# A fourth weight buffer in the expert stage of a transformer layer on eight cores

## The chip, the cores and the metric

The kernel runs on the eight cores of one Trainium2 chip. Each core executes the same program on its own half of one of four sequences, and no core waits for another. The time of a run is the device time, in microseconds, of the slowest core. A profile shows one execution in detail.

## The reference

One pre-norm transformer layer over four sequences of 4096 tokens of width 2048: causal attention with 16 heads, then a mixture of eight experts (top two of eight per token) with shared expert weights beside it.

```python
x = x + attn(layernorm(x), W_qkv, b_qkv, W_out, b_out)
n = layernorm(x)
logits = n @ gate_w.T
topk_vals, topk_idx = top_k(logits, 2)
w = softmax(topk_vals)
comb = zeros((tokens, 8)).at[rows, topk_idx].add(w)
g = einsum('nh,ehm->enm', n, Wg)          # 8 experts, h = 2048, m = 512
u = einsum('nh,ehm->enm', n, Wu)
eo = einsum('enm,emh->enh', silu(g) * u, Wd)
y = einsum('ne,enh->nh', comb, eo)
y = y + silu(n @ sWg) * (n @ sWu) @ sWd   # shared, m = 1024
x = x + y
```

Every expert is computed for every token, and `comb` is zero where an expert was not chosen.

## The kernel before

A core owns 2048 tokens, 16 tiles of 128. Stages follow one another: projection of the queries, projection of keys and values over the whole sequence, attention, output projection with the second layer norm, and last the expert stage, which the change touches. Each stage begins behind a fence: `em.fence()` makes every later instruction wait until everything issued before has ended.

The code writes one list of instructions for each engine, in program order, and each engine works its list in order. `Res` objects record who last wrote and who has since read a buffer; `emit` and `dma` put the waits that follow from them ahead of the instruction, in the same list. The lists "y" (SyncE) and "g" (GpSimd) issue DMAs. So a DMA whose buffer is still being read holds up all DMAs behind it on its list.

The expert stage makes two passes (`pa`, L711) over eight token tiles each. A pass does this:

- It loads the eight normalized tiles `hnt_7` from `hn_s` on SyncE (L715, two buffers), transposes each in 16 matmuls (helper at L226), and copies the result to `hnf`.
- It sets `y_sb`, the float32 accumulator of the eight tiles, to zero on VectorE (L724).
- It computes the router (L729 to L764) for each tile.
- For each expert `e` it issues three weight loads on GpSimd, `wg`, `wu` and `wd`, each into one slot, and then runs over the tiles. `gut_part` does 16 matmuls with `wg` (L773, called g here) and 16 with `wu` (L779, called u), then the activation and the product `td_7`. `y_part` of the tile before does four groups of four matmuls with `wd` (L805), each added into `y_sb` by VectorE (L811). `tp_part` transposes `td_7`. After the last tile its own `y_part` follows alone.
- Four loads `swg`, `swu` (two halves each) follow with the matmuls L838 and L844, and two loads `swd` with L872.
- At its end it loads each tile of the residual `h_s` into `ht_7` (L885), adds it to `y_sb` on VectorE (L888), and stores the sum (L892). The first pass ends with a fence.

A slot is a buffer of 8192 bf16 values in each partition. The weights lie in memory as float32, `[128, 8192]` for each load, and are converted to bf16 in transit. A pass makes 30 such loads, numbered here 0 to 29: 3e, 3e+1 and 3e+2 for expert e, then `swg` 24, `swu` 25, `swg` 26, `swu` 27, `swd` 28 and 29. There are three slots, taken in turn by `load_slot` (L681): load n goes to the slot of load n-3 and waits on GpSimd until the last matmul that reads load n-3 has ended. The end of the pass has two `ht_7` buffers and one `ot_7`.

Of the kernel before, what the change touches and what calls it, by code (L numbers as in the profile page):

```python
# [7 lines left out]
F32 = mybir.dt.float32  # L8
BF16 = mybir.dt.bfloat16
# [120 lines left out]
H = 2048  # L130
# [9 lines left out]
def build_nc(S=4096, debug=False):  # L140
# [23 lines left out]
    out = d("out", [OWN, H], F32, "ExternalOutput")  # L164
# [5 lines left out]
    h_s = d("h_s", [nQT, 128, H], F32, SK)  # L170
# [6 lines left out]
    with contextlib.ExitStack() as top:  # L177
        E_ = top.enter_context
        sb = lambda n, shp, dt: E_(nc.sbuf_tensor(n, shp, dt))
        em = Emitter(nc, top)  # L180
# [20 lines left out]
                reads=[r_bqkv], writes=[r_sbq])  # L201
# [6 lines left out]
        for j4 in range(4):  # L208
            em.emit("v", lambda E, j4=j4: E.tensor_copy(ident512[:, j4 * 128:(j4 + 1) * 128],
                                                        ident_bf[:]),  # L210
                    reads=[r_ident], writes=[r_id512])
# [84 lines left out]
        for o in range(16):  # L296
            em.dma("g", lambda E, o=o: E.dma_start(out=wq8[o][:], in_=wqkv_t[o]),
                   writes=[r_wq8[o]])
        for n in range(nOQ):
# [4 lines left out]
            for o in range(16):  # L304
# [12 lines left out]
                    reads=[r_ps4[pj], r_sbq], writes=[r_qst[sj]])  # L317
                em.dma("y", lambda E, o=o, n=n, sj=sj: E.dma_start(
                    out=qf_s[o][:, n * 512:(n + 1) * 512], in_=qst[sj][:]),
                    reads=[r_qst[sj]], writes=[r_qfs[o]])  # L320
# [40 lines left out]
        for o in range(16, 48):  # L361
            em.dma("g", lambda E, o=o: E.dma_start(out=wkv[o - 16][:], in_=wqkv_t[o]),
                   writes=[r_wkv[o - 16]])
        for n in range(nSQ):
            rdt = [r_xnfr[tt % 8] for tt in range(n * 4, n * 4 + 4)]
            c0 = (n % 2) * 512
            for oo in range(32):
# [13 lines left out]
                    reads=[r_ps4[pj], r_bqkv], writes=[r_kst[sj]])  # L381
                if o < 32:
                    em.dma("y", lambda E, o=o, n=n, sj=sj: E.dma_start(
                        out=kf_s[o - 16][:, n * 512:(n + 1) * 512], in_=kst[sj][:]),
                        reads=[r_kst[sj]], writes=[r_kfs[o - 16]])
                else:
                    em.dma("y", lambda E, o=o, n=n, sj=sj: E.dma_start(
                        out=vf_s[o - 32][:, n * 512:(n + 1) * 512], in_=kst[sj][:]),
                        reads=[r_kst[sj]], writes=[r_vfs[o - 32]])
# [181 lines left out]
        if debug:  # L571
# [14 lines left out]
                reads=[r_boutf], writes=[r_boutbf])  # L586
# [12 lines left out]
        r_hs = [Res() for _ in range(nQT)]  # L599
        r_hns = [Res() for _ in range(nQT)]  # L600

        for i in range(16):
            em.dma("g", lambda E, i=i: E.dma_start(out=wout_sb[:, i * H:(i + 1) * H], in_=wout_t[i]),
                   writes=[r_wout[i]])

        for qt in range(nQT):
            k = qt % 2
            em.dma("y", lambda E, qt=qt, k=k: E.dma_start(out=xt_6[k][:],
                                                          in_=x_own[qt * 128:(qt + 1) * 128, :]),
                   writes=[r_xt6[k]])  # L610
            for oc in range(4):
# [9 lines left out]
                    for i in range(16)  # L621
                ]
                em.emit_group("t", fns,
                              reads=[r_ones, r_boutbf] +
                                    [r_afm[(i, qt)] for i in range(NH)] + r_wout,
                              writes=[r_ps4[pj]])
                em.emit("v", lambda E, oc=oc, k=k, pj=pj: E.tensor_add(
                    ht_6[k][:, oc * 512:(oc + 1) * 512], ps4[pj], xt_6[k][:, oc * 512:(oc + 1) * 512]),
                    reads=[r_ps4[pj], r_xt6[k]], writes=[r_ht6[k]])
            em.dma("y", lambda E, qt=qt, k=k: E.dma_start(out=h_s[qt], in_=ht_6[k][:]),  # L630
                   reads=[r_ht6[k]], writes=[r_hs[qt]])
            emit_ln(ht_6[k], r_ht6[k], hn_6[k], r_hn6[k], sm_6[k], r_sm6[k], bnb_6[k], r_bnb6[k])
            em.dma("y", lambda E, qt=qt, k=k: E.dma_start(out=hn_s[qt], in_=hn_6[k][:]),
                   reads=[r_hn6[k]], writes=[r_hns[qt]])
# [6 lines left out]
        sb7 = lambda n, shp, dt: p7.enter_context(nc.sbuf_tensor(n, shp, dt))  # L641
        TPP = nQT // 2
        hnf = sb7("hnf", [128, IC * TPP * 128], BF16)
        y_sb = sb7("y_sb", [128, TPP * H], F32)
        slot = [sb7(f"slot{j}", [128, 8192], BF16) for j in range(3)]
        gate_bf = sb7("gate_bf", [128, 128], BF16)
        comb = sb7("comb", [128, TPP * 8], F32)
        lgt = sb7("lgt", [128, 16], F32)
# [2 lines left out]
        td_7 = [sb7(f"td7_{k}", [128, 512], BF16) for k in range(2)]  # L651
        tdf_7 = [sb7(f"tdf7_{k}", [128, 512], BF16) for k in range(2)]
        tdfs = [sb7(f"tdfs_{k}", [128, TPP * 512], BF16) for k in range(2)]
        ht_7 = [sb7(f"ht7_{k}", [128, H], F32) for k in range(2)]
        hnt_7 = [sb7(f"hnt7_{k}", [128, H], BF16) for k in range(2)]
        r_hnt7 = [Res(), Res()]
        ot_7 = [sb7("ot7_0", [128, H], F32)]

        r_slot = [Res() for _ in range(3)]
        r_gate = Res()  # L660
        r_comb = Res()
        r_lgt = Res()
# [3 lines left out]
        r_tdf = [Res(), Res()]  # L666
        r_tdfs = [Res(), Res()]
        r_hnf = [Res() for _ in range(TPP)]
        r_ht7 = [Res(), Res()]
        r_ot7 = [Res()]  # L670
        r_y = Res()
        st_toks = []

# [5 lines left out]
        slot_rr = [0]  # L679

        def load_slot(fns, rds=()):  # L681
            j = slot_rr[0]
            slot_rr[0] = (j + 1) % 3
            em.dma("g", [
                (lambda E, fn=fn, j=j: fn(E, slot[j])) for fn in fns
            ], reads=list(rds), writes=[r_slot[j]])
            return j
# [23 lines left out]
        for pa in range(2):  # L711
            t0 = pa * TPP
            for t in range(TPP):
                kb = t % 2
                em.dma("y", lambda E, t=t, pa=pa, kb=kb: E.dma_start(  # L715
                    out=hnt_7[kb][:], in_=hn_s[pa * TPP + t]),
                    reads=[r_hns[pa * TPP + t]], writes=[r_hnt7[kb]])
# [9 lines left out]
            for t in range(TPP):  # L727
# [4 lines left out]
                    for i in range(IC)  # L732
                ], reads=[r_gate, r_hnf[t]], writes=[r_lgps])
                em.emit("v", lambda E: E.tensor_copy(lgt[:, 0:8], lg_ps[:, 0:8]),
                        reads=[r_lgps], writes=[r_lgt])
                em.emit("v", lambda E: E.reduce_max(sm7[:, 0:1], lgt[:, 0:8], axis=AX.X),
                        reads=[r_lgt], writes=[r_sm7])
                em.emit("v", lambda E: E.tensor_scalar(lgt[:, 8:16], lgt[:, 0:8], sm7[:, 0:1],
                                                       None, ALU.is_equal),
                        reads=[r_lgt, r_sm7], writes=[r_lgt])  # L740
# [5 lines left out]
                        reads=[r_comb], writes=[r_sm7])  # L746
                em.emit("v", lambda E: E.tensor_sub(sm7[:, 2:3], sm7[:, 1:2], sm7[:, 0:1]),
                        reads=[r_sm7], writes=[r_sm7])
                em.emit("s", lambda E: E.activation(sm7[:, 3:4], sm7[:, 2:3], AF.Exp,
                                                    bias=0.0, scale=1.0),  # L750
                        reads=[r_sm7], writes=[r_sm7])
                em.emit("v", lambda E: E.tensor_scalar(sm7[:, 4:5], sm7[:, 3:4], 1.0, None, ALU.add),
                        reads=[r_sm7], writes=[r_sm7])
                em.emit("v", lambda E: E.reciprocal(sm7[:, 5:6], sm7[:, 4:5]),
                        reads=[r_sm7], writes=[r_sm7])
                em.emit("v", lambda E: E.tensor_mul(sm7[:, 6:7], sm7[:, 3:4], sm7[:, 5:6]),
                        reads=[r_sm7], writes=[r_sm7])
# [8 lines left out]
                    reads=[r_lgt], writes=[r_comb])  # L766
# [49 lines left out]
            for e in range(NEXP):  # L816
                jg = load_slot(wg_loader(wg, e))
                ju = load_slot(wg_loader(wu, e))
                jd = load_slot(wd_loader(e))
                prev = None  # L820
                for t in range(TPP):
                    gut_part(t, e, jg, ju)
                    if prev is not None:
                        y_part(prev, jd)
                    tp_part(t)
                    prev = t
                y_part(prev, jd)

            for half in range(2):
# [3 lines left out]
                for t in range(TPP):  # L833
# [13 lines left out]
                        for i in range(IC)  # L847
                    ], reads=[r_slot[ju], r_hnf[t]], writes=[r_ups])
                    em.emit("s", lambda E, kb=kb, g_ps=g_ps: E.activation(sil_7[kb][:], g_ps[:], AF.Silu),
                            reads=[r_gps], writes=[r_sil[kb]])  # L850
                    em.emit("v", lambda E, kb=kb, u_ps=u_ps: E.tensor_mul(td_7[kb][:], sil_7[kb][:], u_ps[:]),
                            reads=[r_sil[kb], r_ups], writes=[r_td[kb]])
# [13 lines left out]
            for half in range(2):  # L866
                jd = load_slot(swd_loader(half))
                for t in range(TPP):
                    for oc in range(4):
# [11 lines left out]
                            reads=[r_yps[yj]], writes=[r_y])  # L881

            for t in range(TPP):
                k = t % 2
                em.dma("y", lambda E, t=t, pa=pa, k=k: E.dma_start(out=ht_7[k][:],  # L885
                                                                  in_=h_s[pa * TPP + t]),
                       reads=[r_hs[pa * TPP + t]], writes=[r_ht7[k]])
                em.emit("v", lambda E, t=t, k=k: E.tensor_add(  # L888
                    ot_7[0][:], y_sb[:, t * H:(t + 1) * H], ht_7[k][:]),
                    reads=[r_y, r_ht7[k]], writes=[r_ot7[0]])  # L890
                gt = pa * TPP + t
                st_toks.append(em.dma("y", lambda E, gt=gt: E.dma_start(  # L892
                    out=out[gt * 128:(gt + 1) * 128, :], in_=ot_7[0][:]),
                    reads=[r_ot7[0]]))
            if pa == 0:
                em.fence()

# [67 lines left out]
```

How the kernel before makes its waits and increments, by code:

```python
    def _wait(self, eng, tok):  # L48
        key, v = tok
        if self.known[eng].get(key, 0) >= v:
            return
        sem = self._sem(key)
        self.q[eng].append(lambda E, sem=sem, v=v: E.wait_ge(sem, v))
        self.known[eng][key] = v
# [21 lines left out]
    def emit(self, eng, fn, reads=(), writes=()):  # L76
        self._pre(eng, reads, writes)
        sem = self.esem[eng]
        self.q[eng].append(lambda E, fn=fn, sem=sem: fn(E).then_inc(sem, 1))
        self.ecnt[eng] += 1
        return self._post((eng, self.ecnt[eng]), reads, writes)
# [1 line left out]
    def emit_group(self, eng, fns, reads=(), writes=()):  # L83
        self._pre(eng, reads, writes)
        sem = self.esem[eng]
        for fn in fns[:-1]:
            self.q[eng].append(fn)
        self.q[eng].append(lambda E, fn=fns[-1], sem=sem: fn(E).then_inc(sem, 1))
        self.ecnt[eng] += 1
        return self._post((eng, self.ecnt[eng]), reads, writes)
# [1 line left out]
    def dma(self, qn, fns, reads=(), writes=()):  # L92
        if callable(fns):
            fns = [fns]
        lane = self.lrr[qn]
        self.lrr[qn] = (lane + 1) % self.lanes
        key = (qn, lane)
        sem = self.lsem[key]
        prev = self.lcnt[key]
        if prev > 0:
            self._wait(qn, (key, prev))
        self._pre(qn, reads, writes)
        for fn in fns:
            self.q[qn].append(lambda E, fn=fn, sem=sem: fn(E).then_inc(sem, 16))
        self.lcnt[key] = prev + 16 * len(fns)
        return self._post((key, self.lcnt[key]), reads, writes)
```

## Time and profile before

| | us |
|---|---|
| median of two runs (6299.86 and 6448.4) | 6374.13 |
| the profiled execution, its time | 6287.51 |
| its span on the slowest core (core 2) | 6286.0 |
| matmul busy time in the span (75%) | 4732.5 |
| VectorE busy time in the span (33%) | 2105.4 |
| ScalarE busy time in the span (24%) | 1525.2 |

The page gives busy times over the whole span. What a change to one stage is worth has to be read inside that stage: the expert stage takes the last third of the span, from about 3968 us on. In the timeline a row is a run of equal instructions: its start and its duration in us, the engine, the line, what it writes and reads, and in square brackets how long its engine had been idle and what ended that.

### The profile page before, as it was taken

The page shows a single profiled execution, that of the slowest core. Times are in us where ns is not written, and L with a number is a line of the kernel's source. Part 1 is how long each engine was busy: PE and PEld are TensorE (multiplying, and loading weights), DVE is VectorE, ACT ScalarE, POOL GpSimd, SP SyncE. Part 2 cuts the span into 40 slices and gives each one's busy share as a digit, 9 for nine tenths or more (in the row PEclk, how much of TensorE's full clock was granted, in tenths as well). Part 3 has the DMA queues.
Part 4 walks back from the last instruction along what each step waited for, and adds up shares of the span by engine and source line. Part 5 has one row for each costly group of instructions (what it writes and reads, how often), then busy time and mean ns, then how long its engine had stood idle before and what let it go on. Part 6 is the DMA issues. An engine that isn't in the chain of part 4 may idle for free.

```text
span 6286.0 us, 80410 instructions; the slowest of 8 cores (6235.5 to 6286.0 us)
## 1 busy us (share of the span) xinstructions
PE 4732.5 (75%) x23680; PEld 2166.1 (34%) x23680; DVE 2105.4 (33%) x4448; ACT 1525.2 (24%) x2532; POOL 85.8 (1%) x161
## 2 busy tenths in 40 slices
PE   4757788889667776677667759598988927989894
PEld 2323333434333333333333324233333413433341
DVE  2121111110455544555455514322222233223214
ACT  2222222221444444444444410100000101100010
POOL 0000000000000000000000000000000000000000
PEclk9878888999676767677767779699999968999997
DMA  5146111111100000000000044424233252133233
GB/s 136 63 114 139 61 56 57 57 57 39 62 24 18 18 18 34 18 18 18 28 18 11 1 111 168 118 42 80 47 75 67 55 158 57 41 81 62 59 68 114
DMA packets 95454, 387.24 MB, mean 62 GB/s; under 512 B 12865, under 2 KB 54081, under 8 KB 68417
## 3 DMA queue, kind: packets, MB, share of 16 engines
q0 software_dynamic: 22608, 176.24, 13.9%
q1 hardware_dynamic: 72434, 205.85, 9.4%
q8 instruction: 217, 3.56, 0.2%
q14 instruction: 195, 1.60, 0.1%
HBM read 457.61 MB, written 83.89 MB: 86 GB/s over the span
## 4 chain that ended last, share of the span: by engine, by line
PE 58%; DVE 14%; DMA 13%; ACT 8%; issue 6%; DVEq 1%; ACTq 0%; SPq 0%; POOL 0%; POOLq 0%
PE psA L371 7%; PE psB L371 7%; DVE cmax L468 6%; PE psC L773 6%; ACT pt L477 6%; DMA slot<-wu 5%; PE psA L805 4%; PE psD L779 4%; PE psB L779 4%; PE psC L546 3%; PE psA L462 3%; PE psD L546 3%; PE psB L462 2%; PE psT L226 2%; PE psA L307 2%
## 5 line engine op out<-in xcount | busy, mean ns | idle before, releaser
L462 PE MATMUL psA<-qf,kf 128*128 128x512 bf16 (+3 forms) x1280 | 542.9, 454 | 195.1 <-DVE cmax L468 87.6
L462 PE MATMUL psB<-qf,kf 128*128 128x512 bf16 (+3 forms) x1280 | 515.0, 433 | 151.5 <-DVE cmax L468 64.8
L805 PE MATMUL psA<-slot,tdf 128*128 128x512 bf16 x2048 | 483.6, 378 | 38.2 <-ACT tdf L231 16.7
L244 DVE BATCH_NORM_STATS2 bnb<-xt 128x6 f32<-128x512 f32 x208 | 144.2, 693 | 1074.7 <-DMA xt<-x_seq 821.7
L477 ACT ACTIVATE pt<-psA,biasap 128x512 bf16<-128x512 f32 (+3 forms) x640 | 402.3, 629 | 388.4 <-DVE psA L474 215.1
L773 PE MATMUL psC<-slot,hnf 128*128 128x512 bf16 x2048 | 469.2, 383 | 27.0 <-DMA slot<-wg 27.0
L371 PE MATMUL psA<-xnf_r,wkv 128*128 128x512 bf16 x2048 | 461.0, 384 | 0.0
L468 DVE TENSOR_REDUCE cmax<-psA 128x1 f32<-128x512 f32 (+1 forms) x640 | 407.5, 637 | 137.4 <-PE psA L462 92.3
L371 PE MATMUL psB<-xnf_r,wkv 128*128 128x512 bf16 x2048 | 452.5, 379 | 0.0
L477 ACT ACTIVATE pt<-psB,biasap 128x512 bf16<-128x512 f32 (+3 forms) x640 | 395.5, 618 | 112.5 <-DVE psB L474 61.2
L811 DVE SCALAR_TENSOR_TENSOR y_sb<-psA,y_sb 128x512 f32<-128x512 f32 x512 | 354.1, 692 | 153.7 <-PE psA L805 114.1
L468 DVE TENSOR_REDUCE cmax<-psB 128x1 f32<-128x512 f32 (+2 forms) x640 | 373.3, 583 | 56.5 <-DVE cmax L468 7.1
L226 PE MATMUL psT<-ident_bf,xn 128*128 128x128 bf16 x832 | 97.0, 309 | 360.6 <-DVE xn L254 360.6
L779 PE MATMUL psD<-slot,hnf 128*128 128x512 bf16 x1024 | 260.6, 413 | 89.2 <-DMA slot<-wu 89.2
L462 PEld LDWEIGHTS psA<-qf,kf 128*128 128x128 bf16 x1280 | 122.6, 101 | 559.0 <-issue 530.1
L231 ACT ACTIVATE tdf<-psT 128x512 bf16<-128x512 bf16 x128 | 76.4, 597 | 947.2 <-PE psT L226 947.2
L462 PEld LDWEIGHTS psB<-qf,kf 128*128 128x128 bf16 x1280 | 133.0, 104 | 500.9 <-issue 463.1
L805 PEld LDWEIGHTS psA<-slot,tdf 128*128 128x128 bf16 x2048 | 181.3, 97 | 317.1 <-issue 138.9
L371 PEld LDWEIGHTS psA<-xnf_r,wkv 128*128 128x128 bf16 x2048 | 202.6, 99 | 246.4 <-issue 11.3
L371 PEld LDWEIGHTS psB<-xnf_r,wkv 128*128 128x128 bf16 x2048 | 200.4, 98 | 241.6
L773 PEld LDWEIGHTS psC<-slot,hnf 128*128 128x128 bf16 x2048 | 195.5, 98 | 250.0 <-issue 42.1
L787 DVE SCALAR_TENSOR_TENSOR td<-sil,comb,psD 128x512 bf16<-128x512 f32 x64 | 47.9, 748 | 548.7 <-PE psD L779 548.7
(118 smaller groups left out, 4449.6 us busy)
## 6 DMA issues: line engine op xcount, KB each, us to landing
xt<-x_own SPq DMA_DIRECT2D x36, 1024.0 KB, 5.9
xt<-x_seq SPq DMA_DIRECT2D x32, 1024.0 KB, 6.2
slot<-wg POOLq DMA_DIRECT2D x16, 2048.0 KB, 13.5
slot<-wu POOLq DMA_DIRECT2D x16, 2048.0 KB, 19.8
slot<-wd POOLq DMA_DIRECT2D x16, 2048.0 KB, 20.7
wkv<-wqkv_t POOLq DMA_DIRECT2D x32, 512.0 KB, 21.1
kf_s<-kst SPq DMA_DIRECT2D x128, 128.0 KB, 1.9
vf_s<-kst SPq DMA_DIRECT2D x128, 128.0 KB, 1.9
```

The costliest lines, as they stand in the source:

```text
L226: (lambda E, j=j, i=i, tb=tb: E.transpose(tb[:, i * 128:(i + 1) * 128], srcs[j], ident_bf[:]))
L244: em.emit("v", lambda E, i=i: E.bn_stats(bnb[:, i * 6:(i + 1) * 6], xa[:, i * 512:(i + 1) * 512]), reads=[r_xa], writes=[r_bnb])
L307: (lambda E, i=i, o=o, n=n, pj=pj: E.matmul(ps4[pj], wq8[o][:, i * 128:(i + 1) * 128], xnow[:, i * OWN + n * 512: i * OWN + (n + 1) * 512] ...
L371: (lambda E, i=i, oo=oo, c0=c0, pj=pj: E.matmul(ps4[pj], wkv[oo][:, i * 128:(i + 1) * 128], xnf_r[:, i * 1024 + c0: i * 1024 + c0 + 512], ...
L462: em.emit("t", lambda E, kt=kt, g=g, hb=hb, jmin=jmin, N=N, stb=stb: E.matmul(stb[:, 0:N], kf_sb[hb][:, kt * 128:(kt + 1) * 128], qf_sb[hb ...
L468: em.emit("v", lambda E, N=N, kt=kt, stb=stb, gb=gb: E.reduce_max(cmax[gb][:, kt:kt + 1], stb[:, 0:N], axis=AX.X), reads=[r_st], writes=[r ...
L477: em.emit("s", lambda E, kt=kt, N=N, stb=stb, gb=gb: E.activation(pt_sb[gb][:, kt * 512: kt * 512 + N], stb[:, 0:N], AF.Exp, bias=bias_ap[ ...
L546: fns.append(lambda E, kt=kt, jr=jr, gb=gb, hb=hb, av=av, nkt=nkt: E.matmul(av, pt_sb[gb][:, kt * 512 + jr * 128: kt * 512 + (jr + 1) * 12 ...
L773: (lambda E, i=i, t=t, jg=jg: E.matmul(g_ps[:], hnf[:, i * TPP * 128 + t * 128: i * TPP * 128 + (t + 1) * 128], slot[jg][:, i * 512:(i + 1 ...
L779: (lambda E, i=i, t=t, ju=ju: E.matmul(u_ps[:], hnf[:, i * TPP * 128 + t * 128: i * TPP * 128 + (t + 1) * 128], slot[ju][:, i * 512:(i + 1 ...
L805: (lambda E, mc=mc, oc=oc, kb=kb, jd=jd, yj=yj: E.matmul(y_ps[yj], tdf_7[kb][:, mc * 128:(mc + 1) * 128], slot[jd][:, mc * 2048 + oc * 512 ...
L811: em.emit("v", lambda E, t=t, oc=oc, yj=yj: E.scalar_tensor_tensor(y_sb[:, t * H + oc * 512: t * H + oc * 512 + 512], y_ps[yj], 1.0, y_sb[ ...
```

## The change

The number of slots goes from three to four. The room comes from the end of the pass: one of the two `ht_7` buffers and `ot_7` go (8 KB in each partition each, and a slot is 16 KB), and the residual sum is written in place into `y_sb` and stored from there. The result of each tile's sum has a record of its own, `r_yfin[t]`, so that a later tile's sum does not wait for an earlier tile's store. The order of all instructions on all lists stays the same. Load n now goes to the slot of load n-4 and waits for that one's last reader.

```diff
-        slot = [sb7(f"slot{j}", [128, 8192], BF16) for j in range(3)]
+        slot = [sb7(f"slot{j}", [128, 8192], BF16) for j in range(4)]
@@
-        ht_7 = [sb7(f"ht7_{k}", [128, H], F32) for k in range(2)]
+        ht_7 = [sb7("ht7_0", [128, H], F32)]
@@
-        ot_7 = [sb7("ot7_0", [128, H], F32)]
-
-        r_slot = [Res() for _ in range(3)]
+
+        r_slot = [Res() for _ in range(4)]
@@
-        r_ht7 = [Res(), Res()]
-        r_ot7 = [Res()]
+        r_ht7 = [Res()]
+        r_yfin = [Res() for _ in range(TPP)]
@@
         def load_slot(fns, rds=()):
             j = slot_rr[0]
-            slot_rr[0] = (j + 1) % 3
+            slot_rr[0] = (j + 1) % 4
@@
             for t in range(TPP):
-                k = t % 2
-                em.dma("y", lambda E, t=t, pa=pa, k=k: E.dma_start(out=ht_7[k][:],
-                                                                  in_=h_s[pa * TPP + t]),
-                       reads=[r_hs[pa * TPP + t]], writes=[r_ht7[k]])
-                em.emit("v", lambda E, t=t, k=k: E.tensor_add(
-                    ot_7[0][:], y_sb[:, t * H:(t + 1) * H], ht_7[k][:]),
-                    reads=[r_y, r_ht7[k]], writes=[r_ot7[0]])
+                em.dma("y", lambda E, t=t, pa=pa: E.dma_start(out=ht_7[0][:],
+                                                              in_=h_s[pa * TPP + t]),
+                       reads=[r_hs[pa * TPP + t]], writes=[r_ht7[0]])
+                em.emit("v", lambda E, t=t: E.tensor_add(
+                    y_sb[:, t * H:(t + 1) * H], y_sb[:, t * H:(t + 1) * H], ht_7[0][:]),
+                    reads=[r_y, r_ht7[0]], writes=[r_yfin[t]])
                 gt = pa * TPP + t
-                st_toks.append(em.dma("y", lambda E, gt=gt: E.dma_start(
-                    out=out[gt * 128:(gt + 1) * 128, :], in_=ot_7[0][:]),
-                    reads=[r_ot7[0]]))
+                st_toks.append(em.dma("y", lambda E, gt=gt, t=t: E.dma_start(
+                    out=out[gt * 128:(gt + 1) * 128, :], in_=y_sb[:, t * H:(t + 1) * H]),
+                    reads=[r_yfin[t]]))
```

## Rows read from the trace of the kernel before

**Rows 1.** The slowest core: span and mean granted clock of TensorE.

```profile
core 2: 6286.0 us, clock 0.832
```

**Rows 2.** Waits of TensorE in the expert stage: total us, times, longest.

```profile
PE psT L226 <- DMA hnt<-hn_s: 119.6, 7, 90.3
PE psD L779 <- DMA slot<-wu: 89.2, 14, 7.2
...
PE psC L773 <- DMA slot<-wg: 27.0, 14, 4.2
...
PE psD L844 <- DMA slot<-swu: 21.1, 4, 6.1
...
PE psC L838 <- DMA slot<-swg: 3.3, 2, 2.2
```

**Rows 3.** Timeline, pass 1, from one expert to the next, and the issue that begins the change after.

```profile
5386.42 3.62 PE L773 MATMUL psC<-slot,hnf 128*128 128x512 bf16 x16
...
5397.32 3.62 PE L773 MATMUL psC<-slot,hnf 128*128 128x512 bf16 x16
...
5400.77 3.62 PE L779 MATMUL psB<-slot,hnf 128*128 128x512 bf16 x16
...
5401.48 0.53 POOL L690 DMA_DIRECT2D slot<-wg  x1 [86.15 <-PE psC L773]
...
5404.93 0.53 POOL L690 DMA_DIRECT2D slot<-wu  x1 [2.92 <-PE psB L779]
...
5414.32 3.61 PE L773 MATMUL psC<-slot,hnf 128*128 128x512 bf16 x16 [0.80 <-DMA slot<-wg]
...
5424.45 5.14 PE L779 MATMUL psD<-slot,hnf 128*128 128x512 bf16 x16 [6.52 <-DMA slot<-wu]
...
5500.38 0.53 POOL L690 DMA_DIRECT2D slot<-wg  x1 [85.79 <-PE psC L773]
```

**Rows 4.** Timeline, first and last boundaries: the loads' issues and the matmuls after them.

```profile
4135.41 0.54 POOL L690 DMA_DIRECT2D slot<-wg  x1 [156.16 <-PE psC L773]
...
4151.50 5.04 PE L773 MATMUL psC<-slot,hnf 128*128 128x512 bf16 x16 [4.16 <-DMA slot<-wg]
4163.76 5.72 PE L779 MATMUL psD<-slot,hnf 128*128 128x512 bf16 x16 [7.22 <-DMA slot<-wu]
...
4851.23 0.53 POOL L696 DMA_DIRECT2D slot<-swg  x1 [86.75 <-PE psC L773]
...
6083.14 5.19 PE L844 MATMUL psD<-slot,hnf 128*128 128x512 bf16 x16 [4.73 <-DMA slot<-swu]
```

**Rows 5.** Timeline, pass 0, start of the first expert, its weights already there.

```profile
4060.58 3.62 PE L779 MATMUL psD<-slot,hnf 128*128 128x512 bf16 x16
...
4065.54 3.61 PE L773 MATMUL psC<-slot,hnf 128*128 128x512 bf16 x16
...
4072.44 2.79 PE L805 MATMUL psA<-slot,tdf 128*128 128x512 bf16 x11
```

**Rows 6.** Timeline and windows at the start of pass 0 (windows: before GB/s, the DMA share).

```profile
3978.57 0.68 POOL L693 DMA_DIRECT2D slot<-wd  x1
...
4023.51 1.86 PE L226 MATMUL psT<-ident_bf,hnt 128*128 128x128 bf16 x16 [9.80 <-DMA hnt<-hn_s]
...
4029.06 1.86 PE L226 MATMUL psT<-ident_bf,hnt 128*128 128x128 bf16 x16 [1.15 <-DMA hnt<-hn_s]
...
3990.00:4010.00 20.00, 1.86 (x16) 1.62 (x16) 0.00 (x0) 2.05 (x2) 0.00 (x0) 0.50 1.03 191
```

**Rows 7.** Timeline, end of pass 1, and DMA issues of the page (KB, us to landing).

```profile
6208.31 0.43 SPq L885 DMA_DIRECT2D ht<-h_s  x1
6217.16 2.29 DVE L888 TENSOR_TENSOR ot<-y_sb,ht 128x2048 f32<-128x2048 f32 x1 [9.32 <-DMA ht<-h_s]
...
out<-ot SPq DMA_DIRECT2D x16, 1024.0 KB, 4.8
```

**Rows 8.** Windows, core 2: length, busy us (x) of PE, PEld, DVE, ACT, POOL; clock.

```profile
700.00:740.00 40.00, 40.00 (x187) 18.12 (x186) 0.00 (x0) 8.24 (x12) 0.00 (x0) 1.00 0.11 37
```

## The prediction

> **What bounds the kernel now.** I read four views. The view of the cores gives the one that sets the time, core 2 with 6286.0 us [rows 1]; its execution took 6287.51 us, 1.5 more than the span. Then the waits of TensorE inside the expert stage, since only that stage changes. The largest, on `hnt<-hn_s`, is mostly one wait of 90.3 us for the residual sums and stores between the two passes [rows 2]. The next are on the slots: 89.2 us on `wu` in 14 waits, 27.0 on `wg` in 14, 21.1 on `swu` in 4 and 3.3 on `swg` in 2, together 140.6 us [rows 2]. `wd` and `swd` have no row: they are hidden now.
>
> Then the timeline, to see why these waits exist. Inside an expert TensorE is the bound: one tile follows the other at 5397.32 - 5386.42 = 10.9 us [rows 3] with no DMA wait. At the change of expert, the load of `wg` is issued at 5401.48, when the last g has released its slot, and `wu` at 5404.93. The next g begins at 5414.32 after a wait of 0.80, and its u only at 5424.45 after 6.52 [rows 3]. So the two loads land about 12.9 and 23.0 us after the first issue, one behind the other, 10.1 apart. In pass 0 it is slower: 16.1 and 28.4 us, 12.3 apart [rows 4].
>
> The wait has a second price. The u after it takes 5.14 us where one without a wait takes 3.62 [rows 3]. The granted clock has two levels, 1.2 and 2.4 GHz. At the higher level the 16 matmuls take 3.6 us, and some of those behind a wait run at the lower one. I added this excess over 3.62 for all 18 u groups that waited, 14 of `wu` and 4 of `swu` (the first 5.72, the last 5.19 [rows 4]): 35.8 us. Two g groups in pass 0 (the first 5.04 [rows 4], against 3.61) add 3.1.
>
> **The change, part by part.** *Loads.* Load n now waits for the readers of load n-4. For expert e+1 this gives:
> - `wg` takes the slot of `wd` of expert e-1, free about one expert earlier. It is long there when wanted.
> - `wu` takes the slot of `wg` of expert e: it is issued where `wg` is issued now.
> - `wd` takes the slot of `wu`: it is issued where `wu` is issued now, 3.45 us later.
>
> On GpSimd nothing else is queued. The `wg` of the expert after waits behind this `wd` and for the end of the last `y_part`, and has most of an expert's time. The shared loads follow the same scheme: `swu` 25 is issued at the last g of expert 7, and `swg` 26, `swu` 27 and both `swd` come early.
>
> So `wu` now does what `wg` did, with a later deadline. Without its wait the next g would start at 5414.32 - 0.80 = 5413.52, 12.0 us after the issue, and its u 3.45 later (5400.77 - 5397.32 [rows 3]): deadline 15.5 us. The first landing is at 12.9 in this boundary and 16.1 at worst [rows 3, 4], so at most 0.6 us is left, in the first few boundaries of pass 0. `wd` does what `wu` did. It is first read after g and u of the second tile: 12.0, plus 3.45 and 4.96 (4065.54 - 4060.58) to the second g, plus 6.9 (4072.44 - 4065.54) [rows 5], makes 27.3 us. It lands at 23.0, and at 28.4 at worst, so at most 1.1 is left, again in early boundaries. I take 3 us for what remains (bounds: 0, and 18 times 1.1, 20 us).
>
> Removed are therefore 140.6 + 35.8 + 3.1 = 179.5 us. A check from the other side: from 4135.41 to 4851.23 seven experts take 102.3 us each [rows 4]. Without waits an expert takes 4.2 (last g to its release, 5401.48 - 5397.32), 12.0, 8.4 and six times 10.9, which is 90.0. Pass 0 thus carries 7 x 12.3 = 86 us of loss, and pass 1, at 98.9 an expert (5500.38 - 5401.48 [rows 3]), 7 x 8.9 = 62. Together that is 148, and the terms of `wg` and `wu` sum to the same.
>
> *The start of a pass.* Here the change costs something. Slots are free, so loads 0 to 2 are issued at once (the third at 3978.57) and now load 3 as well. They fill the DMA engines (share 1.03), and the `hnt` loads on SyncE's queue, which TensorE needs first, crawl: the sixth transpose starts at 4023.51, and when the slot loads are over the eighth follows by 4029.06 [rows 6]. A fourth load prolongs this. At most that costs its share of the busy stretch, (4023.51 - 3978.57) / 3 = 15 us, and at least nothing, if it stood wholly behind the `hnt` loads. The two spacings above, 12.3 and 10.1, are the nearest rows for the load alone, and the last `hnt` is issued before it would end. I take 10 a pass, 20 in all (0 to 30).
>
> The Trainium skill ("DMA: Bandwidth & Descriptors", Specifications) gives about 358 GB/s from memory for each core. An estimate by it puts the 4.19 MB of float32 at 11.7 us, which lies between the two spacings; with 11.7 a pass the sum below would end 3.4 us higher.
>
> *The end of a pass.* One `ht_7` instead of two costs nothing now: SyncE works in order, so the next load already stands behind the store, which waits for the sum. It is issued at 6208.31, and the sum starts at 6217.16 after 9.32 us of waiting for it [rows 7]. The in-place sum is the same operation on the same amount, 2.29 us. Freedom from `ot_7` gains nothing: a store lands in 4.8 us, inside those 9.32 [rows 7]. The zeroing of `y_sb` in pass 1 waits for the stores, but the fence makes it do so already. Lower bound 0. Should a sum come to wait for part of a store as well, at most the 4.8 us for 14 tiles, 67 us: a rival.
>
> *Sum.* 6287.5 - 179.5 + 3 + 20 = 6131 us. The lower of the two timed runs, 6299.86, is 12.4 above the profiled execution and would give 6143; the median, 6374.13, lies 86.6 above it and would give 6218. I take 6137, between the first two.
>
> **The rivals.**
> - *The stall stays, on `wu`.* If in the new order the two loads shared the engines and did not land one after the other, `wu` would take the 19.5 us from its own issue that it takes now (5424.45 - 5404.93 [rows 3]). That is 4.0 past its deadline, and the clock loss would stay: 18 x 4.0 + 35.8 + 20 = 128 us, leaving 52 saved, 6236 us. Against it: `wg` is not slowed by a `wu` issued 3.45 us behind it, and lands 10.1 before it.
> - *The sums at the end get slower.* 67 us on top: 6198 us. Only if the store out of `y_sb` holds up the next sum, for which no record of the new code asks.
> - *The clock.* The stage's 7680 matmuls of 512 columns take 7680 x 3.45 / 16 = 1656 us at the higher level. Closer packing could bring a lower granted clock. The 156 us are gone once the mean grant over these matmuls is 1656 / (1656 + 156) = 0.914, and at 0.80 the cost is 414 us: 6545, slower. Against it: a stretch of the projection with TensorE busy for 40.00 of 40.00 us has a granted clock of 1.00 [rows 8]. The Trainium skill ("TensorE: Matmul & The Clock Gate", Part 1) says that a peak-current limit lowers a die's clock when three of its cores run dense matmuls; the row does not agree for this execution, since all cores run this stage alike.
>
> **How the numbers follow.** Forecast 0.78, its own range 6108 (no cost at a pass start, nothing left) to 6158 (30 and 20 us, on the profiled time). The stall stays 0.10, the sums 0.06, the clock 0.06. About 2%, 126 us here, is what a measurement of this kernel can tell from no change. The forecast's range lies over that, below 6162; the second and third case lie within it. So faster 0.78, same 0.16, slower 0.06. The range goes from 6105 to 6245, which takes in the `wu` case with some of the difference between executions, and leaves the clock case out.
>
> **What would show it.** Right: no wait of L773 or L838 on `wg` or `swg` after the first expert, waits on `wu` and `swu` near zero, every u group at 3.6 us, 90 us from expert to expert, four loads at each pass start with the last `hnt` transposes about 10 us later, and the sums still 11 us apart. Wrong: u groups that still wait 4 us or more, or `wd` appearing as a wait of L805; a start of pass that grows by over 15 us; a granted clock under 1.00 inside an expert.

## The result and the profile after

The changed kernel is faster: its time is 0.9758 of that of the kernel before, with a 95% interval of 0.9734 to 0.9782. The medians are 6160.41 us over 12 runs and 6296.94 us over 10 runs. Both kernels have executions in which the cores of a die (cores 0 to 3, or 4 to 7) were granted a lower clock and took longer; the medians include them, but the ratio and all comparisons below leave those executions, or the cores of that die, out. The profiled execution of the changed kernel took 6131.42 us, where that of before took 6287.51. Its slowest core is core 7, with 6129.6 us; core 2, the slowest before, has 6126.7. I compare core 2 with core 2 where a single core is read.

The waits of TensorE in the expert stage of core 2 (total us, times, longest), to be held against [rows 2]:

```profile
PE psT L226 <- DMA hnt<-hn_s: 127.8, 6, 84.7
...
PE psD L778 <- DMA slot<-wu: 7.1, 5, 2.2
```

The rows of `wg`, `swu` and `swg` are gone. Of 140.6 us of waits for slots 7.1 are left. The stage's lines have moved up by one or two: g is L772, u is L778, the sum is L886.

The timeline of core 2 in pass 1, from one expert to the next, answers to [rows 3]:

```profile
5313.00 3.62 PE L772 MATMUL psC<-slot,hnf 128*128 128x512 bf16 x16
5316.45 3.62 PE L778 MATMUL psB<-slot,hnf 128*128 128x512 bf16 x16
5317.16 0.53 POOL L689 DMA_DIRECT2D slot<-wu  x1 [76.62 <-PE psC L772]
...
5320.61 0.53 POOL L692 DMA_DIRECT2D slot<-wd  x1 [2.93 <-PE psB L778]
...
5328.96 3.62 PE L772 MATMUL psC<-slot,hnf 128*128 128x512 bf16 x16
5329.66 0.53 POOL L689 DMA_DIRECT2D slot<-wg  x1 [8.52 <-PE psA L804]
5332.41 3.62 PE L778 MATMUL psD<-slot,hnf 128*128 128x512 bf16 x16
5337.27 3.61 PE L772 MATMUL psC<-slot,hnf 128*128 128x512 bf16 x16
...
5406.81 0.53 POOL L689 DMA_DIRECT2D slot<-wu  x1 [76.62 <-PE psC L772]
```

Where `wg` was issued at the last g, `wu` is issued now. The next g begins 11.8 us later (5328.96 - 5317.16) and u another 3.45 later, both without a wait and both at 3.62 us for 16 matmuls. So `wu` had 15.3 us (5332.41 - 5317.16). From expert to expert it is 89.65 us (5406.81 - 5317.16), where it was 98.9.

For the rest I divide the stage at six events: the first `hnt` issue of each pass, its first g, and its first residual sum. The timeline of core 2:

```profile
3970.07 59.08 SPq L714 DMA_DIRECT2D hnt<-hn_s  x8
...
4066.92 5.38 PE L772 MATMUL psC<-slot,hnf 128*128 128x512 bf16 x16
...
4978.03 2.29 DVE L886 TENSOR_TENSOR y_sb<-y_sb,ht 128x2048 f32<-128x2048 f32 x1 [0.17 <-DVE y_sb L877]
...
5057.04 28.54 SPq L714 DMA_DIRECT2D hnt<-hn_s  x5
...
5146.94 6.37 PE L772 MATMUL psC<-slot,hnf 128*128 128x512 bf16 x16
...
6049.78 2.29 DVE L886 TENSOR_TENSOR y_sb<-y_sb,ht 128x2048 f32<-128x2048 f32 x1 [0.17 <-DVE y_sb L877]
```

and the same events in the kernel before:

```profile
3968.77 57.01 SPq L715 DMA_DIRECT2D hnt<-hn_s  x8
...
4055.49 4.82 PE L773 MATMUL psC<-slot,hnf 128*128 128x512 bf16 x14
...
5062.55 2.29 DVE L888 TENSOR_TENSOR ot<-y_sb,ht 128x2048 f32<-128x2048 f32 x1 [0.17 <-DVE y_sb L878]
...
5147.23 44.66 SPq L715 DMA_DIRECT2D hnt<-hn_s  x8
...
5222.84 5.26 PE L773 MATMUL psC<-slot,hnf 128*128 128x512 bf16 x16
...
6205.55 2.29 DVE L888 TENSOR_TENSOR ot<-y_sb,ht 128x2048 f32<-128x2048 f32 x1 [0.17 <-DVE y_sb L878]
```

The differences of these numbers, in us. The last two columns are the means of the same stretches over the eight cores.

| stretch | core 2 before | core 2 after | change | mean before | mean after |
|---|---|---|---|---|---|
| up to the stage | 3968.8 | 3970.1 | +1.3 | 3961.5 | 3964.8 |
| start, pass 0 | 86.7 | 96.9 | +10.1 | 85.1 | 94.8 |
| experts, pass 0 | 1007.1 | 911.1 | -96.0 | 993.2 | 907.0 |
| end, pass 0 | 84.7 | 79.0 | -5.7 | 80.8 | 76.6 |
| start, pass 1 | 75.6 | 89.9 | +14.3 | 79.4 | 90.4 |
| experts, pass 1 | 982.7 | 902.8 | -79.9 | 983.3 | 902.2 |
| end, pass 1 | 80.4 | 76.9 | -3.5 | 76.7 | 77.5 |

On core 2 the sum is -159.3, which is 6126.7 - 6286.0. In the mean of the cores the two expert stretches lost 167.3 us, 8.5 less than on core 2 (175.8).

### The profile page after: what moved, and what is told of

Same layout as the page of the kernel before. It is cut to its first block, busy times and chain, and to the rows that moved or that the text cites. A ratio compares the mean times of both kernels' runs of the same rounds, so it can differ in the third digit from the quotient of the medians.

```text
span 6129.6 us, 80368 instructions; the slowest of 8 cores (6094.1 to 6129.6 us)
## 1 busy us (share of the span) xinstructions
PE 4690.2 (77%) x23680; PEld 2159.1 (35%) x23680; DVE 2105.1 (34%) x4448; ACT 1525.1 (25%) x2532; POOL 85.0 (1%) x161
## 4 chain that ended last, share of the span: by engine, by line
PE 57%; DVE 16%; DMA 10%; ACT 8%; issue 7%; DVEq 1%; SPq 0%; ACTq 0%; POOL 0%; POOLq 0%
PE psA L371 7%; PE psB L371 7%; PE psC L772 7%; DVE cmax L468 7%; ACT pt L477 6%; PE psA L804 5%; PE psD L778 4%; PE psB L778 3%; PE psC L546 3%; PE psD L546 3%; PE psA L462 3%; DMA xt<-x_own 3%; PE psB L462 3%; PE psT L226 3%; PE psA L307 2%
## 5 line engine op out<-in xcount | busy, mean ns | idle before, releaser
L772 PE MATMUL psC<-slot,hnf 128*128 128x512 bf16 x2048 | 468.1, 382 | 0.0
L772 PEld LDWEIGHTS psC<-slot,hnf 128*128 128x128 bf16 x2048 | 196.5, 98 | 218.8 <-issue 7.2
L778 PE MATMUL psD<-slot,hnf 128*128 128x512 bf16 x1024 | 233.1, 381 | 6.2 <-DMA slot<-wu 6.2
L778 PE MATMUL psB<-slot,hnf 128*128 128x512 bf16 x1024 | 231.5, 379 | 0.0
## 6 DMA issues: line engine op xcount, KB each, us to landing
slot<-wu POOLq DMA_DIRECT2D x16, 2048.0 KB, 14.3
```

The source lines that it names most:

```text
L772: (lambda E, i=i, t=t, jg=jg: E.matmul(g_ps[:], hnf[:, i * TPP * 128 + t * 128: i * TPP * 128 + (t + 1) * 128], slot[jg][:, i * 512:(i + 1 ...
L778: (lambda E, i=i, t=t, ju=ju: E.matmul(u_ps[:], hnf[:, i * TPP * 128 + t * 128: i * TPP * 128 + (t + 1) * 128], slot[ju][:, i * 512:(i + 1 ...
```

## The experiments

Four things were open. Does a new wait simply take its place by the deadline arithmetic? Was the second price of a wait really the clock? Does the fourth load explain the longer starts? And what do the shorter ends come from?

**The order of two loads.** The changed kernel, with `wu` loaded ahead of `wg` for each expert.

```diff
-                jg = load_slot(wg_loader(wg, e))
-                ju = load_slot(wg_loader(wu, e))
+                ju = load_slot(wg_loader(wu, e))
+                jg = load_slot(wg_loader(wg, e))
```

> The changed kernel with four slots, but each expert's first two loads are issued in the order wu, wg instead of wg, wu. Now wg is the load that is issued only when a slot comes free, 3.45 us later than wu was (at the end of the last u), and it is wanted 3.45 us earlier, by the first g: deadline 12.0 - 3.45 = 8.6 us after its issue, against 15.5. Own theory (a load alone lands 12.5 to 17 us after its issue, and what counts is the deadline): waits on wg return at each of 14 changes of expert, 4 to 8 us each, about 70 us, with one slow group of matmuls behind most of them (1.5 to 2.5 us each, 25 us); nothing on wu. 6131 + 95 = 6226 us (ratio 0.991). Rival: the number of slots alone decides, and the order in which they are filled does not matter; then 6131 (0.976).

The ratio to before is 0.9893 (0.9817 to 0.9968), and the profiled span 6252.4 us. TensorE's waits on core 1:

```profile
PE psC L772 <- DMA slot<-wg: 81.3, 14, 8.2
```

and a change of expert in its timeline:

```profile
5383.84 0.53 POOL L689 DMA_DIRECT2D slot<-wg  x1 [89.15 <-PE psB L778]
...
5397.04 5.30 PE L772 MATMUL psC<-slot,hnf 128*128 128x512 bf16 x16 [4.69 <-DMA slot<-wg]
```

`wg` is issued when the last u has ended, lands 13.2 us later (5397.04 - 5383.84), and TensorE waits 4.69 for it. All 14 changes of expert wait, none on `wu`, and the g behind is slow again. On core 2 the experts took 954.2 and 950.2 us, 90.5 more than in the changed kernel; 95 was expected. In the mean it is 53.8 us more in pass 0, and 47.5 more in pass 1 if cores 0 and 1 are left out, 101 together. Those two cores were granted 0.84 from 5990 to 6100 us, where core 2 was granted 1.00. So four slots alone do not hide the loads. The load that is issued last must also be the one that is wanted late. The two executions compared took 6253.97 and 6239.18 us, 123 and 108 more than the 6131.42 of the changed kernel. The profiled one of them, the 6253.97, also lost time ahead of the stage: its slowest core, core 3, began the stage 31 us later than in the changed kernel. So 3.45 us less on one side and 3.45 us less on the other gave back some two thirds of the 156 us gained. The ratios of the two versions can't be subtracted from each other: beside this one the kernel before took 6289 to 6333 us, and beside the changed kernel 6284 to 6301.

**The clock behind a wait.** The kernel before, with TensorE kept busy while it waits for `wu`.

```diff
                 ], reads=[r_slot[jg], r_hnf[t]], writes=[r_gps])
+                if t == 0 and e > 0:
+                    em.emit_group("t", [
+                        (lambda E, jg=jg: E.matmul(
+                            lg_ps, hnf[:, 0:128], slot[jg][:, 0:512],
+                            start=True, stop=True))
+                        for _ in range(27)
+                    ], reads=[r_slot[jg], r_hnf[0]], writes=[r_lgps])
                 em.emit_group("t", [
```

> The kernel before, with 27 matmuls of 512 columns (5.8 us, their result unused) between g and u of the first tile of experts 1 to 7, that is in the time that TensorE waits for wu (6.0 to 7.2 us). Nothing is left out. Own theory: the u groups of 5.1 to 6.5 us behind these waits are slow because TensorE stood still; kept busy, they take 3.6 us, 29 us less over 14 of them: 6258 us (ratio 0.9954), with the landing of wu unchanged. Rival: they are slow because the next load (wd) is being written at the same time; then they stay at 5.1 to 6.5 us and the ratio is 1.000. Second rival: the clock falls already in the shorter waits before g; then part of it stays.

The profiled span is 6258.1 us where 6258 was expected. The first and the third change of expert on its core 6, as the timeline shows them (L773 is g, L780 the filling, L786 u):

```profile
4140.61 0.53 POOL L690 DMA_DIRECT2D slot<-wg  x1 [155.56 <-PE psC L773]
4157.13 4.95 PE L773 MATMUL psC<-slot,hnf 128*128 128x512 bf16 x16 [4.59 <-DMA slot<-wg]
4161.91 5.99 PE L780 MATMUL psB<-slot,hnf 128*128 128x512 bf16 x26
4167.74 3.62 PE L786 MATMUL psD<-slot,hnf 128*128 128x512 bf16 x16
...
4343.63 0.53 POOL L690 DMA_DIRECT2D slot<-wg  x1 [88.49 <-PE psC L773]
4357.53 3.61 PE L773 MATMUL psC<-slot,hnf 128*128 128x512 bf16 x16 [1.94 <-DMA slot<-wg]
4360.98 5.99 PE L780 MATMUL psB<-slot,hnf 128*128 128x512 bf16 x27
4368.30 3.61 PE L786 MATMUL psD<-slot,hnf 128*128 128x512 bf16 x15 [1.33 <-DMA slot<-wu]
```

The u groups take 3.62 us, though `wd` is being written as before. The waits for `swu` were not filled, and in the same execution the matmuls behind them are still slow:

```profile
4855.74 5.50 PE L851 MATMUL psD<-slot,hnf 128*128 128x512 bf16 x16 [6.07 <-DMA slot<-swu]
```

So it is the standing still, and not the transfer beside it, that makes them slow. Nothing was to be gained on the landing of `wu`; what was gained is the clock. The mean of the eight cores' expert stretches fell by 14.6 and 10.6 us, 25 in all, where the sum had 29 for these 14 groups. Some g groups behind waits for `wg` are still slow (4.95 at 4157.13), as the second rival had it for its part. The timed runs left no interval; their lowest is 6259.63 us beside 6291.92 for the kernel before.

**The fourth load, held.** The changed kernel, with the fourth load of each pass behind the last `hnt` transposes.

```diff
-                jg = load_slot(wg_loader(wg, e))
+                jg = load_slot(wg_loader(wg, e),
+                               rds=[r_hnf[TPP - 1]] if e == 1 else ())
```

> The changed kernel, with one wait more: the fourth slot load of each pass waits until the last hnt tile of the pass has been transposed. Own theory: the 24.4 us by which the two starts of a pass grew come from this fourth load on the DMA engines, so they come back: from the first hnt issue to the first g 87 and 76 us as before, instead of 97 and 90, and about 6131 - 24 = 6107 us in all (ratio to before 0.972). Rival: the starts grew for another reason (the phase between neighbouring cores); then they stay at 97 and 90 and the time at 6131 (0.976).

The ratio is 0.9712 (0.967 to 0.9754), and the profiled span 6112.6 us. The starts are back: in the mean of eight cores 84.5 and 80.9 us, against 94.8 and 90.4 in the changed kernel and 85.1 and 79.4 before. That is 19.8 us for the two, and it settles the cause. On core 2 pass 1 came back only from 89.9 to 80.0, and not to the 75.6 of before, so some 4 of its 14.3 us were not this load's. Its 75.6 had been below the mean of 79.4.

**All loads of a start, held.** The same wait on the first load (`e == 0`), so that all four stand behind the `hnt` tiles.

> The changed kernel, but all slot loads of a pass wait until its last hnt tile has been transposed. Own theory: the hnt loads then run alone, at 3.5 to 4 us a tile, so the transposes end about 30 us after the first issue instead of 72 and 64; the router chain of 26 us that follows hides the first two weight loads (12.9 and 23.0 us). From first issue to first g: 56 to 60 us instead of 97 and 90, 67 us less in two passes, 6064 us (ratio 0.965). Rival: the slot loads, begun 30 us later, are late for the first g and u; then 10 to 15 us of waits on wg and wu appear in each pass and the time is 6085 to 6095.

No ratio is on record for this version, and its profiled execution is read on cores 4 to 7. The slowest of them has 6059.1 us, where 6064 was expected. From first issue to first g it takes 51.6 and 54.0 us in their mean, a little less than expected, and 80 us less than the changed kernel for both passes. The timeline of core 6:

```profile
3963.35 20.93 SPq L714 DMA_DIRECT2D hnt<-hn_s  x8
...
3984.60 1.87 PE L226 MATMUL psT<-ident_bf,hnt 128*128 128x128 bf16 x16 [0.73 <-DMA hnt<-hn_s]
3987.51 1.86 PE L226 MATMUL psT<-ident_bf,hnt 128*128 128x128 bf16 x16 [1.04 <-DMA hnt<-hn_s]
3991.30 0.54 POOL L689 DMA_DIRECT2D slot<-wg  x1 [19.04 <-ACT hnf L231]
...
4014.41 5.48 PE L772 MATMUL psC<-slot,hnf 128*128 128x512 bf16 x15 [0.24 <-issue]
4019.73 3.62 PE L778 MATMUL psD<-slot,hnf 128*128 128x512 bf16 x16
```

Alone on the DMA engines a tile comes every 3 us. The weights, issued at 3991.30, arrive under the router, and the first g and u wait for nothing. The rival that they come late did not occur. It also shows how dear the collision already was in the kernel before: its starts took 85.1 and 79.4 us in the mean, 33 and 25 more than these.

**The end of a pass alone.** Three slots, with the new end.

```diff
-        slot = [sb7(f"slot{j}", [128, 8192], BF16) for j in range(4)]
+        slot = [sb7(f"slot{j}", [128, 8192], BF16) for j in range(3)]
@@
-            slot_rr[0] = (j + 1) % 4
+            slot_rr[0] = (j + 1) % 3
```

> Three slots as before, but the end of a pass as in the changed kernel (one residual buffer, sum in place). Own theory: the in-place sum is worth nothing by itself; the 9 us that the two ends of pass got shorter on core 2 come from the neighbouring cores' transfers falling at another time. Then the ratio to before is 1.000 (within 0.15%), the waits on wu and wg stay at 89 and 27 us, and the steps from sum to sum are 9.7 to 12 us as before. Rival: the in-place sum itself shortens each step; then 4 to 5 us a pass are gained, 6278 to 6282 against 6287.5, with steps of 9.7 us even where a neighbour is busy. Second rival: one buffer costs something; then steps over 12 us and a time above 6290.

> Once more three slots with the new end of a pass, since in the run before this one neither the profile nor most of its times were undisturbed. Own theory: the new end of a pass is worth nothing; ratio to before 1.000, within 0.2%, ends of a pass between 75 and 85 us on all cores as in the kernel before. Rival: it gains 4 to 5 us a pass; ratio 0.9985 and ends of pass of 77 us at most. Second rival: with one residual buffer it costs something; the cores seen so far allow up to 10 us, ratio 1.0015.

Neither attempt has a ratio. The lowest time of the first is 6303.04 us beside 6291.92 for the kernel before, that of the second 6288.84 beside 6295.92. One is above and the other below, so a difference of 0.2% can't be read from them. In the first profile, cores 4 to 7 have ends of 76.5, 77.8, 83.2 and 74.1 us in pass 0, where those of the kernel before go from 75.3 to 87.2. Core 6 still has one over 80 with the new end, so the in-place sum does not prevent such an end. These cores' waits on `wu` are back at 85 to 91 us. The first rival is weakened by this; a gain or loss of a few us is not excluded.

**Both held loads and early residual tiles.** In addition to the held loads, tiles 0 to 3 of the residual are loaded into the two slots that are free after the shared g and u, 4 and 5 into the slot of the first `swd`, 6 into `ht_7`, and 7 behind the first sum.

```diff
+            rb = [slot[jg][:, 0:4096].bitcast(F32), slot[jg][:, 4096:8192].bitcast(F32),
+                  slot[ju][:, 0:4096].bitcast(F32), slot[ju][:, 4096:8192].bitcast(F32)]
+            em.dma("y", [(lambda E, j=j, pa=pa, b=rb[j]: E.dma_start(out=b, in_=h_s[pa * TPP + j]))
+                         for j in (0, 1)],
+                   reads=[r_hs[pa * TPP], r_hs[pa * TPP + 1]], writes=[r_slot[jg]])
...
             for half in range(2):
                 jd = load_slot(swd_loader(half))
```

> The changed kernel with all slot loads of a pass held until its last hnt tile has been transposed, and the residual tiles loaded ahead: tiles 0 to 3 into the two slots that are free after the last g and u of the shared experts, 4 and 5 into the slot of the first swd, 6 into the residual buffer, 7 behind the first sum. The stores stand behind these loads in SyncE's queue. Own theory: an end of pass takes 77 to 79 us because each sum waits 7.4 us for a load issued only after the store before it; with the data there the eight sums take 8 x 2.4 us and the last store 5, so 25 us, 53 less in each pass. With the 67 to 75 us of the held loads: 6131 - 70 - 106 = 5955 us (ratio 0.948). Rival: the eight stores of 1 MB then set the pace at 4.8 us each one behind the other; then 40 us an end, and 5985.

The ratio is 0.9439 (0.937 to 0.9509), the profiled span 5967.2 us. An end of pass takes 29.2 and 28.9 us in the mean, where 25 were expected and 40 by the rival. The timeline of core 6:

```profile
4948.88 13.30 DVE L904 TENSOR_TENSOR y_sb<-y_sb,slot 128x2048 f32<-128x2048 f32 x6 [0.17 <-DVE y_sb L889]
4951.25 0.32 SPq L910 DMA_DIRECT2D slot<-h_s  x1
4951.68 15.33 SPq L912 DMA_DIRECT2D out<-y_sb  x8
...
4978.21 20.47 SPq L714 DMA_DIRECT2D hnt<-hn_s  x8
```

Six sums now follow one another without waiting, and from the first sum to the next pass it is 29.3 us. In the mean of the cores the two ends gained 96 us on the changed kernel and the two starts 80. Execution against execution, 5969.05 us is 2.6% less than the 6131.42 of the changed kernel. The two ratios would give 3.3%, but this one is again taken beside the 6289 to 6333 us of the kernel before. It is the fastest version here.

## Why the prediction was right

The range of 6105 to 6245 us, the sign and the size held. The forecast itself was 6137 us. The sum for the profiled execution was 6131 us, and the execution took 6131.42. That it agrees to half a us is luck. On core 2 the experts came out 0.7 us from their term, the starts 4.4 longer and the ends 9.2 shorter than forecast, and the stage began 1.3 later; and the changed kernel's slowest core is another one, 2.9 us longer than core 2. The mechanism, loads that land before their deadline and matmuls at the higher clock behind them, is what the traces show.

- **Waits and clock, -179.5, and 3 left over.** Net -176.5 was forecast, and the two expert stretches of core 2 lost 175.8 (96.0 + 79.9, rounded). The 35.8 us of clock loss in it, a fifth of the term, was read from 18 slow u groups. The filled wait confirms the cause for the 14 behind `wu`, and gives 25 us in the mean of the cores where those read on core 2 had 29. The term fits the core it was read from, which had lost more than most: in the mean the experts gained 167.3.
- **The deadline of 15.5 us for `wu`.** It measured 15.3 in the boundary shown. With the two loads swapped, the same arithmetic gave 95 us of loss; core 2 measured 90.5, and the mean is 101. The rival that the stall stays on `wu` fell: with `wd` issued 3.45 us behind it, `wu` landed within 17.3 us at worst, where the rival had 19.5.
- **What remains.** I expected at most 0.6 us of wait on `wu`, in a few boundaries. It was 7.1 in five. The worst landing was not 16.1 us but 17.3. On core 7 one slow u group (5.30 us) came on top. The term was mis-sized from 3 to 7, inside its bounds of 0 to 20. `wd` was never late.
- **The start, +20.** It was 24.4 on core 2 and 20.7 in the mean, and 19.8 came back when the fourth load was held. Cause and size stand. The estimate by the figure from the Trainium skill ("DMA: Bandwidth & Descriptors", Specifications), 11.7 us a pass, gives 23.4; the rows' 20 is closer to the mean and to what came back.
- **The end, 0.** On core 2 it was 9.2 us shorter. In the mean of the cores the end of pass 0 is 4.1 shorter and that of pass 1 is 0.8 longer. I had named sums 11 us apart as a sign of being right, and that sign failed: most of core 2's are 9.7 apart now. I had read one core's end as a property of the code; the last section has what it may come from instead. The rival of slower sums fell for the complete change.
- **The clock of the die.** Inside the experts of the changed kernel the granted clock stayed at 1.00, the level of 2.4 GHz: windows from 4080 to 4700 and from 5170 to 5800 us read 1.00 on every core, but for one of 0.99. So the rival did not occur there. A lower grant under dense work exists all the same. In the execution with the swapped loads cores 0 and 1 read 0.84 from 5990 to 6100 us, and 16 matmuls of the shared experts took 4.37 us there and not 3.62. Nothing here ties it to the fourth slot.

The range was 140 us wide for a sum that missed by less than 1. Its upper part came from one rival that the trace already spoke against.

## What to carry to other kernels

One more buffer does not remove a wait by itself. It makes another load the one that is issued last, here `wu` where it was `wg`, and what decides is that load's own deadline: write down for each load when it is issued, when it lands and when it is first read. Count with every wait of TensorE the slow matmuls behind it. And a deeper buffer issues more at the moment when all buffers are free; put the loads that are wanted first ahead of it, and look for what a freed buffer can hold while it is free.

## What the runs showed of the hardware

A load took longer while the neighbouring core was loading. In pass 0 of the changed kernel core 3 issues 16.2 us ahead of core 2. First core 2, from its timeline:

```profile
4237.28 0.53 POOL L689 DMA_DIRECT2D slot<-wu  x1 [77.31 <-PE psC L772]
...
4254.56 3.61 PE L778 MATMUL psD<-slot,hnf 128*128 128x512 bf16 x16 [1.89 <-DMA slot<-wu]
```

and core 3, from its own:

```profile
4221.11 0.53 POOL L689 DMA_DIRECT2D slot<-wu  x1 [76.61 <-PE psC L772]
4224.56 0.53 POOL L692 DMA_DIRECT2D slot<-wd  x1 [2.93 <-PE psB L778]
4233.58 0.53 POOL L689 DMA_DIRECT2D slot<-wg  x1 [8.49 <-PE psA L804]
4236.33 3.62 PE L778 MATMUL psD<-slot,hnf 128*128 128x512 bf16 x16
```

Core 3's two further loads are in transit while core 2's `wu` is, which lands after 17.3 us; core 3's own `wu` was there within 15.2. A window over each core's stretch from 4237 to 4253 us (before the last number, the DMA share) reads for core 2 and then for core 3:

```profile
4237.00:4253.00 16.00, 14.26 (x67) 5.91 (x65) 6.28 (x9) 1.27 (x3) 1.58 (x3) 1.00 0.88 148
...
4237.00:4253.00 16.00, 14.83 (x75) 6.63 (x74) 4.26 (x6) 2.09 (x4) 0.00 (x0) 1.00 1.02 189
```

Both are at work at once, at 148 and 189 GB/s; in pass 1, from 5317 to 5333 us, core 3's loads are almost over (36 GB/s) and core 2 moves 190. The other pairs agree: in pass 0 of the changed kernel the core that is behind in each pair (0, 2, 4 and 7) waits for `wu` five times, and the core ahead (1, 3, 5 and 6) at most once, for 0.28 us; in pass 1 none waits. The Trainium skill says that the two cores of a memory domain share its bandwidth ("HBM Reference", Specifications (TRN2)), and this agrees with it, if neighbours here are such cores. It also fits the ends of pass: in pass 0 of the kernel before the sums of core 2 follow at 9.8 to 11.8 us, and those of core 3 at 9.7 to 10.0 but for one step of 11.2. That the cores' phase sets the late landings and the longer steps is argued from this, not shown by an experiment.

The clock does not fall behind every wait. On core 2 of the kernel before, the g groups behind waits of 0.7 to 3.9 us for `wg` took 3.61 us, and the two behind 4.14 and 4.16 took 5.30 and 5.04. In the changed kernel core 2's u groups after waits of 0.5 to 2.2 us all took 3.61 us; on core 0 one after 2.50 took 3.61, and on core 7 one after 2.62 took 5.30. With the filled waits, core 6 has 5.18 after 2.53 and 5.30 after 2.11. So the length of the wait alone does not tell whether the matmuls behind it are slow.
